# The closing tiles of the last cross-attention handled two at a time, with VectorE normalising the last eight tiles for the expert dispatch

## The edit

VectorE, after the last tile of the attention, now normalises tiles 8 to 11 for the dispatch. It then takes the closing add, the statistics and the normalising of tiles 12 to 15 in two halves. GpSimd inverts those halves one by one, and the negated and scaled means of groups 2 and 3 are gone. ScalarE normalises tiles 0 to 4 as before and tiles 5 to 7 just ahead of the copy of tile 14's result, and nothing in the dispatch. The last group is transposed, copied and multiplied by the router in two halves, and its second half goes to another bank of PSUM (bank 2).

```diff
+    def normalize_tiles(self, v, tiles):
+        c, g = self.c, tiles[-1] // GROUP
+        v.wait_ge(c.rstd_done, 2 * self.group(g) + (tiles[-1] % GROUP + 1) // 2)
+        for j in tiles:
+            v.tensor_scalar(self.dst[:, j, :], self.src[:, j, :], c.moments[:, j, 0:1],
+                            c.rstd[:, j:j + 1], ALU.subtract, ALU.mult).then_inc(c.normed, 1)
...
-    def add_tiles(self, v, g, tiles, scale, sums):
+    def add_tiles(self, v, g, tiles, scale, sums, halves=2):
         c, own = self.c, self.c.dve_chain
-        v.wait_ge(c.rstd_done, 2 * (self.group(g) + 1))
+        v.wait_ge(c.rstd_done, 2 * self.group(g) + halves)
...
-    def pe_halves(self, t, first, count):
+    def pe_halves(self, t, first, count, bank=None):
...
-    def act_halves(self, a, first, count):
+    def act_halves(self, a, first, count, bank=None):
...
+    def pe_half(self, t, half, turn, weights):
+        c = self.c
+        turn.wait_halves(t, half + 1)
+        for j in range(2 * half, 2 * half + 2):
             last = t.matmul(c.bank[0][:, j * E:(j + 1) * E], c.XT[:, j * P:(j + 1) * P], weights,
                             start=True, stop=True)
         return last
...  NullStage.pool
-        self.following_pool(g, NG - 2)
-        self.post.pool_group(g, NG - 1)
-        self.following_pool(g, NG - 1)
+        following = self.next.norm
+        following.pool_group(g, NG - 2)
+        self.post.pool_half(g, NG - 1, 0)
+        self.post.pool_half(g, NG - 1, 1)
+        following.pool_half(g, NG - 1, 0)
+        following.pool_half(g, NG - 1, 1)
...  NullStage.act
+            if j == NT - 2:
+                self.next.norm.normalize_act(a, (5, 6, 7))
             copy_result(j)
-            if j >= 9:
+            if 9 <= j < NT - 2:
                 self.next.norm.normalize_act(a, (j - 9,))
...  NullStage.dve
-        last = range(NT - 2, NT)
+        following, scale = self.next.norm, self.affine[:, 0, :]
+        first, last = range(NT - GROUP, NT - 2), range(NT - 2, NT)
+        following.wait_normed(v, 2 * GROUP)
+        following.normalize_tiles(v, range(2 * GROUP, 3 * GROUP))
+        half_added = own.step(self.post.add_tiles(v, NG - 1, first, scale, c.X, 1))
         self.post.tile_stats(v, last, s["out_copied"])
-        self.post.add_to(v, NG - 1, self.affine[:, 0, :], c.X, s["added"])
+        v.wait_ge(own.sem, half_added)
+        following.tile_stats(v, first)
+        self.post.add_tiles(v, NG - 1, last, scale, c.X).then_inc(s["added"], 1)
         v.wait_ge(s["added"], NG)
-        self.next.norm.tile_stats(v, range(NT - GROUP, NT))
+        following.tile_stats(v, last)
+        following.normalize_tiles(v, first)
+        following.normalize_tiles(v, last)
...  DispatchStage.act
-        turn.act_group(a, 0)
-        self.norm.normalize_act(a, range(NT - 9, NT - 8))
-        turn.act_group(a, 1)
-        self.norm.normalize_act(a, range(NT - 8, NT - GROUP))
-        turn.act_group(a, NG - 2)
-        self.norm.normalize_act(a, range(NT - GROUP, NT))
-        turn.act_group(a, NG - 1)
+        for g in range(NG - 1):
+            turn.act_group(a, g)
+        turn.act_halves(a, 2 * NG - 2, 1)
+        turn.act_halves(a, 2 * NG - 1, 1, self.LAST_BANK)
...  DispatchStage.pe
-        router.pe_group(t, 1, turn, weights)
-        turn.pe_group(t, 2)
+        turn.pe_group(t, 2)
+        router.pe_group(t, 1, turn, weights)
         router.pe_group(t, 2, turn, weights)
-        turn.pe_group(t, 3)
-        router.pe_group(t, 3, turn, weights).then_inc(c.logits_done, 1)
+        turn.pe_halves(t, 2 * NG - 2, 1)
+        turn.pe_halves(t, 2 * NG - 1, 1, self.LAST_BANK)
+        router.pe_half(t, 2 * NG - 2, turn, weights)
+        router.pe_half(t, 2 * NG - 1, turn, weights).then_inc(c.logits_done, 1)
```

More of the change, by code:

```diff
@@ L293, in pe_group @@
         self.pe_halves(t, 2 * g, 2)
-    def pe_halves(self, t, first, count):
+    def pe_halves(self, t, first, count, bank=None):
         c, g, n = self.c, first // 2, self.per_group
+        bank = self.banks[g % 2] if bank is None else bank
         t.wait_ge(self.ready, self.base + (n * (first + count) // 2 if n > 1 else n * (g + 1)))
@@ L302, in pe_halves @@
             i = j % GROUP
-            last = t.transpose(c.bank[self.banks[g % 2]][:, i * P:(i + 1) * P], self.src[:, j, :], c.ident[:])
+            last = t.transpose(c.bank[bank][:, i * P:(i + 1) * P], self.src[:, j, :], c.ident[:])
         last.then_inc(c.transposed, count)
@@ L318, in act_halves @@
         a.activation(self.dst[:, first * half:(first + count) * half],
-                     c.bank[self.banks[g % 2]][:, at:at + count * half],
+                     c.bank[bank][:, at:at + count * half],
                      ACT.Copy).then_inc(c.turned_done, count)
@@ L635, in pe_group @@
         for j in range(GROUP * g, GROUP * g + GROUP):
+            last = t.matmul(c.bank[0][:, j * E:(j + 1) * E], c.XT[:, j * P:(j + 1) * P], weights,
+                            start=True, stop=True)
+        return last
+    def pe_half(self, t, half, turn, weights):
+        c = self.c
+        turn.wait_halves(t, half + 1)
+        for j in range(2 * half, 2 * half + 2):
             last = t.matmul(c.bank[0][:, j * E:(j + 1) * E], c.XT[:, j * P:(j + 1) * P], weights,
@@ L3159 @@
     NOWHERE = 100000.0
+    LAST_BANK = 2
     def __init__(self, c):
```

## The computation

```python
def _layernorm(x, axis=-1, eps=1e-05):
    m = jnp.mean(x, axis=axis, keepdims=True)
    v = jnp.var(x, axis=axis, keepdims=True)
    return (x - m) / jnp.sqrt(v + eps)

# _L3_xattn_ref, its end: out is the attention's result after Wout
    mu = jnp.mean(out, axis=-1, keepdims=True)
    var = jnp.var(out, axis=-1, keepdims=True)
    return (out - mu) * jax.lax.rsqrt(var + EPS) * ln_scale + ln_bias

# _L3_ffn_ref: cap = 256, 8 experts
    xf = x.reshape(t, d)
    probs = jax.nn.softmax(xf.astype(jnp.float32) @ Wr, axis=-1)
    eidx = jnp.argmax(probs, axis=-1)
    p_tok = jnp.take_along_axis(probs, eidx[:, None], axis=1)[:, 0]
    onehot = jax.nn.one_hot(eidx, E, dtype=jnp.int32)
    rank_all = jnp.cumsum(onehot, axis=0) - onehot
    ...
    xe = xf[dispatch]
    h = jnp.maximum(jnp.einsum('ecd,edf->ecf', xe, W1), 0.0)
    ye = jnp.einsum('ecf,efd->ecd', h, W2)
    ...

x = x + jnp.tanh(g_xattn[3]) * _L3_xattn_ref(_layernorm(x), ctx_2048, ...)
x = x + jnp.tanh(g_ffn[3]) * _L3_ffn_ref(_layernorm(x), Wr, W1, W2)
```

## The kernel as it stood

| What | Before |
|---|---|
| median of 3 executions | 929.79 us |
| the profiled execution's own time | 931.02 us |
| its span in the profile | 929.3 us |
| TensorE busy / VectorE / ScalarE / GpSimd, share of the span | 82% / 68% / 44% / 40% |
| busy in 849 to 854 us: TensorE / VectorE / ScalarE / GpSimd | 2.61 / 1.74 / 2.17 / 2.27 of 5.00 us |
| busy in 854 to 859 us: TensorE / VectorE / ScalarE / GpSimd | 2.99 / 0.57 / 1.16 / 0.00 of 5.00 us |
| granted TensorE clock in 838 to 849 / 849 to 854 / 854 to 870 us | 1.00 / 0.64 / 0.50 |
| granted TensorE clock in 870 to 885 / 885 to 929 us | 0.74 / 0.84 |

### One profiled run, no edit

The page is one execution under the profiler, slowest core; times in us unless marked ns, Lnnn a source line. Parts: engine busy times, 40 slices in busy tenths (PEclk is TensorE's granted clock), DMA queues, the critical chain, the costliest instruction groups (busy, mean ns, idle before and its releaser), DMA issues. The chain is left out here.

```text
span 929.3 us, 14695 instructions
## 1 busy us (share of the span) xinstructions
PE 761.3 (82%) x4955; PEld 519.0 (56%) x4955; DVE 629.1 (68%) x1757; ACT 408.2 (44%) x896; POOL 374.9 (40%) x537
## 2 busy tenths in 40 slices
PE   3576999936898989897899699889999989886473
PEld 1555888814444445443535676557754457665363
DVE  4765322247788887773799976888967778994421
ACT  2034444403666666676244065435530047664310
POOL 6154334167655554500485333221101036543363
PEclk9967999976999999999999989999999989987697
DMA  7604776610000000000000000000010050001320
GB/s 195 266 26 133 205 218 201 206 38 9 15 14 13 12 7 2 1 1 1 1 0 1 1 1 1 1 1 1 1 69 0 22 160 2 23 24 45 91 55 28
DMA packets 52635, 48.59 MB, mean 52 GB/s; under 512 B 6900, under 2 KB 47751, under 8 KB 52306
## 3 DMA queue, kind: packets, MB, share of 16 engines
q1 hardware_dynamic: 49010, 40.06, 14.3%
q0 software_dynamic: 3552, 7.61, 3.0%
HBM read 38.47 MB, written 9.37 MB: 51 GB/s over the span
## 5 line engine op out<-in xcount | busy, mean ns | idle before, releaser
L1738 DVE TENSOR_REDUCE scratch<-psum 128x2 f32<-128x512 f32 (+1 forms) x160 | 106.6, 684 | 36.4 <-PE psum L1445 22.1
L1656 ACT ACTIVATE scratch<-psum 128x512 f32<-128x512 f32 x160 | 94.4, 603 | 67.3 <-PE psum L1465 67.3
L237 POOL TENSOR_SCALAR veps<-moments 128x4 f32<-128x4 f32 (+1 forms) x52 | 10.6, 205 | 239.9 <-DVE moments L158 238.2
L318 ACT ACTIVATE XT<-psum 128x512 f32<-128x512 f32 (+1 forms) x40 | 22.2, 561 | 119.6 <-PE psum L303 119.5
L941 DVE SCALAR_TENSOR_TENSOR scratch<-psum,b_block_bias,scratch 128x256 f32<-128x256 f32 (+1 forms) x48 | 18.6, 429 | 70.9 <-ACT scratch L1103 65.8
L1013 POOL DMA_INDIRECT scratch<-pair_rows,b_gather_at x39 | 39.2, 1005 | 65.2 <-PE psum L1157 42.3
L2616 PE MATMUL psum<-late,scratch 128*128 128x512 f32 x128 | 55.3, 592 | 0.0
L1465 PE MATMUL psum<-scratch,arena 128*128 128x256 bf16 x256 | 49.6, 276 | 5.4 <-ACT scratch L1636 4.4
L303 PE MATMUL psum<-ident,XN 128*128 128x128 f32 x144 | 27.8, 322 | 30.9 <-DVE XN L169 25.6
L1445 PE MATMUL psum<-arena 128*128 128x512 bf16 x128 | 50.8, 402 | 1.2 <-DVE scratch L1738 1.2
L240 POOL TENSOR_TENSOR rstd<-veps,minus_half 128x4 f32<-128x4 f32 (+1 forms) x52 | 49.1, 945 | 6.7 <-POOL veps L237 0.2
(11 more groups left out here) (471 smaller groups left out, 2042.6 us busy)
## 6 DMA issues: line engine op xcount, KB each, us to landing
arena<-in_L_ffn_w SPq DMA_DIRECT2D x72, 128.0 KB, 3.1
arena<-in_L_ffn_wg SPq DMA_DIRECT2D x24, 256.0 KB, 3.2
wide<-in_L_xattn_Wkv SPq DMA_DIRECT2D x1, 2048.0 KB
wide<-in_L_ffn_W SPq DMA_DIRECT2D x1, 2048.0 KB, 8.8
late<-in_L_ffn_W SPq DMA_DIRECT2D x8, 256.0 KB, 6.3
pair_results<-scratch SPq DMA_DIRECT2D x15, 128.0 KB, 3.5
folded_values<-arena SPq DMA_DIRECT2D x3, 512.0 KB, 4.7
scratch<-folded_values SPq DMA_DIRECT2D x3, 512.0 KB, 4.8
```

The source lines that it names most:

```text
L1656: a.activation(out, bank[3 + e % 2][:, :], ACT.Exp).then_inc(s["exp"], 1)
L1738: v.tensor_reduce(out, bank[m % 3][:, :].rearrange("p (h t) -> p h t", t=n), AX.X, ALU.max, negate=True).then_inc(s["maxed"], 1)
```

## A guess before measuring

No engine's throughput but one serial chain from the last attention tile to the router was taken as the bound. Its savings summed to about 4.7 us, logits near 853.6 instead of 858.4, predicting 925.1 us, range 923.7 to 926.9.

## Timing with the edit

Change in run time: -0.66%.

| What | Before | After |
|---|---|---|
| median (lowest to highest), 5 executions each | 930.35 us (929.17 to 931.68) | 925.13 us (921.98 to 925.88) |
| ratio, 95% interval | | 0.9934 [0.9911, 0.9956] |
| the profiled execution's own time | 931.02 us | 922.65 us |
| its span in the profile | 929.3 us | 920.9 us |
| from the start of GpSimd's division of tile 15 to the first routing reduction | 21.97 us | 16.43 us |

What follows compares the result with a forecast made beforehand.

Steps and rivals of the forecast that it cites:

- the sum: Chain behind the last attention result: savings added to about 4.7 us, logits near 853.6 instead of 858.4.
- A microsecond cut here reaches the end: Serial chain before the logits: everything behind waits for it, so its savings should not be given back later.
- The prediction's way to a slower kernel: Expert products: TensorE's clock stays low beyond about 878 us, kernel about 932 us; slower given 0.02.
- copy of the last result to its root: First power on GpSimd, two columns instead of four: its share of 0.4 us saved in two places, 0.2.
- closing add: Two passes take 1.14 us plus about the same again for four tiles; two tiles save 1.1 us.
- statistics, mean, root for the dispatch: Two-tile statistics save about 0.4 us; with shares of the powers' 0.4 and the means' 0.6, 0.9 us.
- scaled mean and normalising: Four tiles on ScalarE take 1.64 us, two on VectorE 0.6, saving 1.0; with the offset gone, 1.3 us.
- transposes: TensorE, last group: two transposes instead of four save 0.55 us.
- copy, router products: End of chain: smaller copy saves 0.2 us, router's second half, partly queued behind its first, 0.5 of 1.89.
- The two-column power: GpSimd: about 0.8 us instead of the 1.007 us median, saving 0.4 us in two places together.
- the normalising of tiles 8 to 11 and the first half's adds fit in: VectorE, idle before: statistics of tiles 14 and 15 still end at about 845.9 us.
- TensorE finish groups 0 to 2 by about 850 us: TensorE's work on the earlier groups should be finished by about 850 us.

## Afterwards

### Why the prediction was right

The prediction was 925.1 us, and the kernel took 925.13 us in the first five executions and 924.80 us in ten more. The mechanism was right: one serial chain at the end of the attention got shorter, and the gain reached the end. That the number came so close is partly luck. The chain shrank by 5.6 us where the sum had 4.7, and the median of the kernel before came out at 930.35 us where the prediction had started from 929.79.

The stretch in the table goes from the start of GpSimd's softmax division of tile 15, the last of the attention, to VectorE's first reduction over all logits. TensorE's granted clock just ahead of it stands beside it.

| Kernel | Granted clock, 829 to 836 us | The stretch | Median | Ratio to before |
|---|---|---|---|---|
| before | 0.57 | 21.97 us | 930.35 us | |
| before, profiled again | 0.56 | 22.29 us | 929.33 us | 1.0004 |
| normalising moved to VectorE, no halves | 0.51 | 20.73 us | 928.62 us | 0.9982 |
| halves, normalising left on ScalarE | 0.58 | 20.75 us | 928.86 us | 1.0000 |
| the change, last group turned whole | 0.64 | 17.67 us | 926.49 us | 0.9960 |
| the change, tiles 12 to 15 on ScalarE | 0.51 | 17.22 us | 925.74 us | 0.9962 |
| the change, profiled again | 0.54 | 16.33 us | 924.80 us | 0.9947 |
| the change, first profile | 1.00 | 16.43 us | 925.13 us | 0.9934 |

**The main cause.** The serial chain from the attention's last result to the router's logits became 5.6 us shorter (21.97 to 16.33 us, in two profiles with the same low clock ahead of it). It did so because it now carries two tiles instead of four at each step, and because ScalarE no longer stands between the norm and the transposes. The medians moved by 5.2 us, and the ratio's intervals, [0.9911, 0.9956] and [0.9926, 0.9969], both hold 5.6 us (a ratio of 0.994).

**"A microsecond cut here reaches the end" was right.** From the routing's first reduction to the end of the span it took 70.91 us before and 70.93 us after, and 71.2 to 71.8 us in the other runs. The prediction's way to a slower kernel was that TensorE's clock stays low in the expert products beyond about 878 us. It did not: the clock was low from 850 to 878 us before, from 844 to 872 us in the first profile of the change, and from 850 to 874 us in the second. Counted from the routing's first reduction it rose 19.4 us later before and 21.6 and 22.4 us later with the change, and the rest of the kernel took the same time all the same.

**The terms of the sum.** The prediction added savings to 4.7 us behind the last result copy. The chain from that copy (845.04 to 858.39 us before, 843.94 to 851.47 us with the change profiled again) in fact shrank by 5.8 us (in the column of predicted savings, the 0.6 us for the negated mean and the offset is split evenly between their two links):

| Link | Predicted saving | Before | After | Saved |
|---|---|---|---|---|
| copy of the last result to its root | 0.2 | 2.33 | 1.90 | 0.4 |
| closing add | 1.1 | 2.22 | 1.16 | 1.1 |
| statistics, mean, root for the dispatch | 0.9 | 2.97 | 1.82 | 1.2 |
| scaled mean and normalising | 1.3 | 2.01 | 0.62 | 1.4 |
| transposes | 0.55 | 1.18 | 0.50 | 0.7 |
| copy, router products | 0.7 | 2.64 | 1.53 | 1.1 |

(Before, the links end at 847.37, 849.59, 852.56, 854.57 and 855.75 us; after, at 845.84, 847.00, 848.82, 849.44 and 849.94 us.) The term most mis-sized is the last link, 0.7 us against 1.1. The prediction let the first half's four router products queue ahead of the second half's and saved only 0.5 us of 1.89, with the smaller copy still ahead of them all. In fact the first half's products ran beside the copy of the second half (849.93 to 850.38 us against 849.97 to 850.35), and only four products of 1.03 us in all were left behind it. In the first profile of the change, where all eight products ran at the lower clock in 1.52 us, the copy was hidden in the same way, and the link took 1.54 us. The two-column power was sized at 0.8 us and took 0.71. The transposes ran at the upper clock in this profile (0.44 us for two), just before it fell at 850.0 us. That is no sure gain: in the first profile of the change the clock had fallen at 844.2 us, and the same two took 0.69 us. The copy of the last result stood 8.62 us behind the division of tile 15 before and 8.80 us after, so the stretch gained the 5.8 us less those 0.2.

**The step with no room to spare.** The prediction had the normalising of tiles 8 to 11 and the first half's adds fit in ahead of the statistics of tiles 14 and 15, because VectorE had idled there (3.34 us before). With the last result copied 8.80 us after the division, they fitted with nothing to spare: VectorE began these statistics 8.79 us after the division. In the first profile of the change the copy came 6.95 us after the division, and VectorE began them at 8.78 us all the same. There VectorE's own work was the limit, not the copy.

**What the prediction did not see: the parts need each other.** It added independent savings. But with the normalising moved and nothing halved, the chain gained 1.2 us, and with everything halved and the normalising left on ScalarE, also 1.2 us. Both together gave 5.6 us. With everything halved and the normalising left on ScalarE, that engine still normalised tiles 8 to 11 between its copies until 849.72 us and reached tile 12 at 851.02 us, although its scaled mean had been there since 848.92. The router products of groups 1 and 2 then kept TensorE from turning tiles 12 and 13 until 853.25 us. With tiles 5 to 11 taken out of the way as the change does it, and only tiles 12 to 15 left on ScalarE, the turn came at 848.77 us and the chain was 3.5 us shorter (20.75 to 17.22 us). The last 0.9 us (17.22 to 16.33 us) is the last four tiles on VectorE without the means. So the backlog of the earlier groups on ScalarE and TensorE had been hidden behind the whole-group chain, by only 2 us: before the change ScalarE finished the copy of group 2 at 850.90 and began on tile 12 at 852.93. Halving the chain without clearing the backlog hands it the critical path. The prediction had asked that TensorE finish groups 0 to 2 by about 850 us. With the change it had by 848.5 us (second profile); with everything halved and the normalising left on ScalarE it needed until 853.4. Part of that delay may be TensorE's order, in which group 1's router products stand behind group 2's transposes: TensorE sat idle for 1.5 us there with these products ready. Both of these runs had that order, and no run had the halves with the order of before.

**The halves on TensorE and ScalarE** are worth 1.3 us: with the last group's transposes, copy and router products put back to whole the stretch took 17.67 us, and with them halved 16.33.

**The clock.** In seven of eight profiles TensorE fell to the lower of its two levels for about 7 us from 828 to 831 us on, in attention code that is the same in all these kernels up to tile 13. It was busy 5.57 of 7 us there in the kernel before. The first profile of the change had none of it, and its last result copy came 6.95 us after the division of tile 15 instead of 8.80. The chain did not gain: VectorE was still adding and normalising and began the last statistics 1.8 us after the copy. So the changed kernel takes the same time with the low stretch (16.33 us) as without it (16.43). Whether the kernel before would gain without it was never seen, as both its profiles had it. An estimate puts it at 1.7 to 2.0 us, by adding its own 13.35 us behind the copy to 6.95. That makes 20.3 us, so by the same estimate the change would be worth about 3.9 us and not 5.6 in an execution without the low stretch. The Trainium skill, in "TensorE: Matmul & The Clock Gate", Part 1, has the gate at only two levels and says that the same kernel can find it in another phase from run to run. The traces agree: the records hold 0.50 and 1.00 alone, and two profiles of the same changed kernel differ in whether the clock fell there at all.

The Trainium skill, in "ScalarE: Activation LUTs", Rules for kernel authors, prices an activation whose bias is a pointer (one value for each row) at about 0.3 us plus 0.83 ns an element. For four tiles of 128 columns that is an estimate of 1.6 us, and the trace has 1.64. The copies to XT, which have no such bias, took 0.38 us for 256 columns and 0.60 for 512, from which an estimate of the fixed part is 0.16 us. Halving the last copy therefore saves 0.22 us by itself; that it then runs beside the first half's router products takes the other 0.38 us off the chain.

### What to carry to other kernels

Where a stage ends in a serial chain over a group of tiles, follow the last two tiles and count every link with two tiles in it; the savings reach the end if everything behind waits for the last one. Before adding up, look at what the helping engines still have queued from the groups before. Work hidden with a microsecond or two to spare becomes the bound once the chain shrinks, so the split and the clearing of the queue have to be made, and judged, together. Judge such a change by a stretch between two marks of the trace, since the executions of this kernel spread over 10 us and the parts are worth 1 to 3.

### What the runs showed of the hardware

A power on GpSimd takes 1.01 us for 128x4 elements and 0.70 us for 128x2, so a half costs 70% of a whole, and two halves cost more than one whole. They pay only because the first runs while the chain is elsewhere.

TensorE's low stretch from about 830 us on does not show in how busy the engine was in the code before it. In the kernel before, TensorE was busy for 4.95 of the 7 us before the clock fell (822.9 to 829.9 us, clock 1.00). In the first profile of the change, which ran that code 2.6 us earlier, it was busy for 4.93 of 7 us at the same place (820.3 to 827.3 us), and the clock did not fall.

One 128x128 pass of the closing add on VectorE took 2.03 us in the kernel before while GpSimd's division of 128x1024 elements, 1.90 us, ran beside it (820.66 and 820.65 us); two of the same passes in a row, with GpSimd's division over, took 0.60 us. In all eight profiles one such pass, of 1.98 to 2.04 us, lies beside the division of tile 15. It is part of the VectorE work that sets the time in the first profile of the change. That the division holds the pass up is read from their always lying together; no run moved one of the two.
